# Four gathers of embedding rows, one call site each instead of one for all

## The edit

Token numbers and segments get two buffers, used in turn. IDX moves to the front of the round and needs only that the embedding of two sequences before is done. Each of the four gathers becomes an entry of its own, GET 0 to 3, ahead of the projections Q 0, K 0, Q 1 and K 1; GpSimd issues it only when TensorE has finished the counted step before that projection. The four EMB entries each move one place forward in the list, to the group of entries before.

```diff
-        idx_now = sb("idx_now", [P, TS], I32)
-        seg_now = sb("seg_now", [P, TS])
+        idx_now = sb("idx_now", [P, 2, TS], I32)
+        seg_now = sb("seg_now", [P, 2, TS])
...
-            ("ET", 0, 1), ("ET", 1, 1), ("ML", 0, 0), ("OUT", 1, -1), ("RO", 0, -1),
-            ("S", 0, 0), ("G", 0, 1), ("RT", 1, -1), ("POOLX", 0, 1),
-            ("S", 1, 0), ("PK", 0, 1), ("Q", 0, 1), ("MT", 0, -1), ("RO", 1, -1), ("EMB", 0, 2),
-            ("S", 2, 0), ("K", 0, 1), ("WO", 0, -1), ("WO", 1, -1), ("MT", 1, -1), ("EMB", 1, 2),
-            ("S", 3, 0), ("Q", 1, 1), ("PV", 0, 1), ("WO", 2, -1), ("WO", 3, -1), ("EMB", 2, 2),
-            ("S", 4, 0), ("K", 1, 1), ("O", 0, 0), ("EMB", 3, 2), ("IDX", 0, 3), ("STATS", 0, 2),
+            ("ET", 0, 1), ("ET", 1, 1), ("ML", 0, 0), ("OUT", 1, -1), ("RO", 0, -1), ("IDX", 0, 3),
+            ("S", 0, 0), ("G", 0, 1), ("RT", 1, -1), ("POOLX", 0, 1), ("EMB", 0, 2),
+            ("S", 1, 0), ("PK", 0, 1), ("GET", 0, 3), ("Q", 0, 1), ("MT", 0, -1), ("RO", 1, -1), ("EMB", 1, 2),
+            ("S", 2, 0), ("GET", 1, 3), ("K", 0, 1), ("WO", 0, -1), ("WO", 1, -1), ("MT", 1, -1), ("EMB", 2, 2),
+            ("S", 3, 0), ("GET", 2, 3), ("Q", 1, 1), ("PV", 0, 1), ("WO", 2, -1), ("WO", 3, -1), ("EMB", 3, 2),
+            ("S", 4, 0), ("GET", 3, 3), ("K", 1, 1), ("O", 0, 0), ("STATS", 0, 2),
...
+            def next_task(self, name, k):
+
+                at_ = [x[:2] for x in ORDER].index((name, k))
+                return next(x[:2] for x in ORDER[at_:] if x in self.tasks)
...
-        def gather_rows(pool, bb, t):
+        def gather_rows(pool, bb, par, t, m=None):
             if not (isinstance(bb, int) and bb == 0):
                 pool.wait_ge(s_h0, TS * bb + t - TS + 1)
             pool.wait_ge(s_idx, bb + 1)
+            if m is not None:
+
+                pool.wait_ge(s_misc, m.done(*m.next_task("GET", t)) - 1)
             stand(pool)
             nc.gpsimd.indirect_dma_start(
                 rows[:, t, :], None, ins["tok_table"],
-                bass.IndirectOffsetOnAxis(idx_now[:, t:t + 1], 0)).then_inc(s_rows[t], 16)
+                bass.IndirectOffsetOnAxis(idx_now[:, par, t:t + 1], 0)).then_inc(s_rows[t], 16)
...
-                    elif name == "IDX":
-                        for t in range(TS):
-                            gather_rows(pool, i + rel, t)
+                    elif name == "GET":
+                        gather_rows(pool, i + rel, (r + rel) % 2, k, m)
...
             elif name == "IDX":
-                if not (isinstance(b, int) and b == 0):
-                    dve.wait_ge(s_h0, TS * b)
-                nc.vector.tensor_copy(seg_now[:, :].unsqueeze(2), seg_all[:, :, bass.ds(b, 1)])
-                nc.vector.tensor_copy(idx_now[:, :].unsqueeze(2), idx_all[:, :, bass.ds(b, 1)]).then_inc(s_idx, 1)
-                dve.wait_ge(s_idx, b + 1)
+                if not isinstance(b, int) or b > 1:
+                    dve.wait_ge(s_h0, TS * b - TS)
+                nc.vector.tensor_copy(seg_now[:, par, :].unsqueeze(2), seg_all[:, :, bass.ds(b, 1)])
+                nc.vector.tensor_copy(idx_now[:, par, :].unsqueeze(2), idx_all[:, :, bass.ds(b, 1)]).then_inc(s_idx, 1)
             elif name == "EMB":
                 into = hres[:, (r + rel) % UNROLL, k, 0:D]
+                dve.wait_ge(s_idx, b + 1)
                 dve.wait_ge(s_rows[k], 16 * b + 16)
```

More of the change, by code:

```diff
@@ L580, in _ @@
             for t in range(TS):
-                gather_rows(pool, 0, t)
+                gather_rows(pool, 0, 0, t)
             power0(pool, 0, 0)
             for t in range(TS):
-                gather_rows(pool, 1, t)
+                gather_rows(pool, 1, 1, t)
             def iteration(i, r):
@@ L1064, in chain @@
             dve.wait_ge(s_v, base + CH["n"])
[L1066 to L1070, removed]
         def dve_split(dve, pieces, m_, left, base):
@@ L1128, in dve_item @@
                                                           in1=P16[:, k, :], op0=ALU.mult, op1=ALU.add), base)
-                nc.vector.scalar_tensor_tensor(out=into, in0=D16[:, :], scalar=seg_now[:, k:k + 1],
+                nc.vector.scalar_tensor_tensor(out=into, in0=D16[:, :], scalar=seg_now[:, par, k:k + 1],
                                                in1=into, op0=ALU.mult, op1=ALU.add).then_inc(s_h0, 1)
@@ L1407, in _ @@
             dve_item(dve, None, -3, 1, "IDX", 0, 3, 0)
+            dve_item(dve, None, -2, 2, "IDX", 0, 3, 0)
             for t in range(TS):
@@ L1411, in _ @@
             dve_item(dve, None, -2, 2, "NORM", 0, 2, 0)
-            dve_item(dve, None, -2, 2, "IDX", 0, 3, 0)
             def iteration(i, r, base=0):
```

## The computation

```python
# x: 32 sequences x 512 token numbers, D = 256
seg = lax.cummax((x == 102).astype(int32), axis=1)
h = (tok_table[x] + pos_table[arange(512)] + seg_table[seg]) * sqrt(D)
n = layernorm(h)
Q, K, V, GQ = n @ wq, n @ wk, n @ wv, n @ wgq          # 16 heads of 16; 8 latent heads
GK, GV = mean8(n @ wgk), mean8(n @ wgv)                # 64 latents a sequence
local = softmax(Q K^T / 4, causal, window of 64) V
rem = (softmax(GQ GK^T / 4, causal) GV) @ r_out_w
h = h + (sigmoid(gl) * local + sigmoid(gr) * rem) @ w_out
# then: 8 experts, each takes its 2048 best tokens (exact top-k, one after the other)
h = h + gelu(layernorm(..)[chosen] @ w1[e] + b1[e]) @ w2[e] + b2[e]
```

## The kernel as it stood

| what | before |
|---|---|
| median of 3 runs | 3187.93 us |
| profiled execution: its own time, its span | 3200.23 us, 3198.4 us |
| TensorE (PE) busy | 2834.6 us, 89% |
| VectorE (DVE) busy | 1800.0 us, 56% |
| ScalarE (ACT) busy | 1091.3 us, 34% |
| GpSimd (POOL) busy | 751.2 us, 23% |
| granted TensorE clock, mean of the span | 0.933 |
| gathers of table rows (line 488), on POOL | 128, 124.7 us, 974 ns each |
| the same, issue to landing | 3.6 us median |

### Profiler output for the unedited kernel

One profiled execution on the slowest core, in us unless ns is written; L12 is line 12 of the kernel. 1 busy time (PEld: TensorE's weight loads), 2 busy tenths in 40 slices (PEclk: granted clock), 3 DMA queues, 4 the chain that ended last, 5 costly groups with the idle time before them and its releaser, 6 DMA issues. The chain is left out here.

```text
span 3198.4 us, 82866 instructions
## 1 busy us (share of the span) xinstructions
PE 2834.6 (89%) x32904; PEld 1906.5 (60%) x32904; DVE 1800.0 (56%) x5503; ACT 1091.3 (34%) x1898; POOL 751.2 (23%) x998
## 2 busy tenths in 40 slices
PE   2899989989999989989989999539999999999998
PEld 1566656666666666666666666416666566666666
DVE  4555555555555555555555555577576675666720
ACT  0333233333323323332333333114334343343433
POOL 1012111111211111121112110013443544434443
PEclk9899999899989989998999999759999999999999
DMA  2001000000000000010001000100111101111020
GB/s 65 13 16 27 16 15 22 22 16 15 28 16 15 22 22 15 15 27 18 15 19 25 15 22 9 42 14 27 60 32 61 63 28 63 35 54 64 28 66 27
DMA packets 51568, 93.71 MB, mean 29 GB/s; under 512 B 7980, under 2 KB 36728, under 8 KB 51096
## 3 DMA queue, kind: packets, MB, share of 16 engines
q0 software_dynamic: 18432, 50.36, 5.7%
q1 hardware_dynamic: 32792, 38.52, 3.6%
HBM read 55.29 MB, written 33.55 MB: 28 GB/s over the span
## 5 line engine op out<-in xcount | busy, mean ns | idle before, releaser
L978 PE MATMUL S_ps<-hT,w 128*128 128x512 f32 x1024 | 476.7, 612 | 14.6 <-ACT hT L687 12.1
L991 PE MATMUL O_ps<-w,hid 128*128 128x256 f32 x2048 | 460.3, 379 | 0.0
L991 PEld LDWEIGHTS O_ps<-w,hid 128*128 128x128 f32 x2048 | 383.0, 190 | 62.5 <-issue 15.3
L1095 DVE TENSOR_REDUCE mxL<-S_ps 128x16 f32<-128x2048 f32 x128 | 293.3, 2292 | 182.8 <-PE S_ps L797 182.7
L505 POOL TENSOR_TENSOR dm<-mv 128x2 f32<-128x2 f32 x64 | 18.8, 294 | 1572.4 <-DVE ve L1190 1572.4
L658 ACT ACTIVATE bdV<-M_ps 64x256 f32<-64x256 f32 x256 | 98.9, 386 | 804.3 <-PE M_ps L893 802.7
L625 ACT ACTIVATE PT<-S_ps 128x2048 f32<-128x2048 f32 x128 | 240.4, 1878 | 278.6 <-PE S_ps L765 278.6
L821 PEld LDWEIGHTS O_ps<-bdV,PT 128*64 128x64 f32 x7680 | 294.7, 158 | 65.6 <-issue 62.0
L978 PEld LDWEIGHTS S_ps<-hT,w 128*128 128x128 f32 x1024 | 189.0, 193 | 221.3 <-issue 210.4
L821 PE MATMUL O_ps<-bdV,PT 128*64 128x34 f32 x7680 | 311.6, 243 | 10.4 <-issue 8.1
L698 ACT ACTIVATE hid<-S_ps,b 128x512 f32<-128x512 f32 x256 | 175.3, 687 | 422.6 <-PE S_ps L978 397.7
(11 more groups left out here) (237 smaller groups left out, 4473.4 us busy)
## 6 DMA issues: line engine op xcount, KB each, us to landing
h_rows<-h SPq DMA_DIRECT2D x64, 256.0 KB, 2.1
w<-in_w SPq DMA_DIRECT2D x16, 1024.0 KB, 5.8
rows<-in_tok_table,idx_now POOLq DMA_INDIRECT x128, 3.6
out_rows<-orow,idx_cur POOLq DMA_INDIRECT x128, 2.4
PT<-in_tables SPq DMA_DIRECT2D x1, 1024.0 KB
b<-in_b SPq DMA_DIRECT2D x8, 128.0 KB, 4.7
hrow<-h_rows,idx_next POOLq DMA_INDIRECT x64
hrow<-h_rows,idx_cur POOLq DMA_INDIRECT x64
```

Of the source, the lines that this page charges most:

```text
L978: mm = nc.tensor.matmul(S_ps[:, m % 2, 0:GT * P], w1[:, c, m * P:(m + 1) * P], hT[g % 2][:, c, :], start=c == 0, stop=c == KC - 1)
L991: mm = nc.tensor.matmul(O_ps[:, q % 2, 0:D], hid[:, m, q * P:(q + 1) * P], w2[:, m, :], start=m == 0, stop=m == FC - 1)
L1095: nc.vector.tensor_reduce(mxL[:, k - 6, :], S_ps[:, :, :].rearrange("p g (h n) -> p (g h) n", n=P), AX.X, ALU.max, negate=True).then_inc(s ...
```

## On the chip

Run time went down by 5.1%.

The kernel takes 3025.39 us (3023.16 to 3025.94, four runs) against 3188.49 us before in the same comparison: a ratio of 0.9487, 95% interval 0.9471 to 0.9504. That is 163 us less, faster by 5.1%; the forecast was 3038 us in a range of 2975 to 3105.

What follows compares the result with a forecast made beforehand. The prediction took TensorE, working through small matmuls, to bound the kernel. Of 6.9 us a round lost to gathers, 2.6 would stay; it took 5.0 us won, 30 x 5.0 = 150 us: 3188 - 150 = 3038 us, range 2975 to 3105.

Steps and rivals of the forecast that it cites:

- The main cause: Four gathers leaving GpSimd back to back slow the 32 latent score matmuls behind them on TensorE; about 6.9 us a round.
- The most that can come back: Upper limit of the gain in the first stage: gathers cost about 6.9 us a round, 30 rounds, 207 us in all.
- The 64.3 us: Time between the latent score matmuls' starts in successive rounds with gathers (623.67 to 687.96), against 54.7 us without.
- the residue: Gather cost staying per round: 1.7 us for the fourth, among small matmuls, half that for the third; 2.6 us.
- The last step of the sum: From 6.9 us a round with 2.6 us staying, it claimed to round down to 5.0 us won in a mean round.
- The ceiling: The most that can come back from the gathers: 6.9 us a round, 207 us over 30 rounds.
- the rounding: Setting the gain of a mean round at 5.0 us, called rounding down, for what the other gathers may leave.
- The reason given for the gain: Beside a four-matmul projection TensorE needs few instructions, so delay is hidden; first two gathers hidden nearly whole.
- The rival: Four gathers apart slow TensorE in four places, 2.5 us each instead of 1.7: 3284 us; chance of slower 0.05.

## Afterwards

### Why the prediction was right, and where its steps missed

**The main cause was named rightly.** The gain comes from TensorE no longer being held up by gathers that leave GpSimd on each other's heels. Before, four gathers left GpSimd within 4 us, and the matmuls behind them came in clumps: in the round measured, 32 latent score matmuls took 5.2 us instead of 1.17, and the round 61.8 us instead of 54.9. With all else of the change kept and only the four gathers put together again in the old place, the kernel took 3176.84 us instead of 3025.39: 151 of the 163 us hang on their being apart. The two token buffers and the earlier embedding bring at most the rest.

**The most that can come back was set at 6.9 us a round, 30 rounds, 207 us. That is too much.** It compared the mean of all rounds with gathers with a round without. But the loop's body is four rounds, and every fourth round holds the jump back, which costs by itself. It is seen in the kernel after (timeline, and one window: its limits and length, busy us of PE, PEld, DVE, ACT, POOL with counts, granted clock, DMA share, GB/s):

```profile
590.29 0.44 PE L857 MATMUL M_ps<-cst,rem 128*128 128x128 f32 x2 [0.25 <-ACT gt L669]
593.99 1.96 PE L848 MATMUL M_ps<-cst,xn 128*128 128x128 f32 x8 [3.26 <-issue]
```

```profile
594.00:597.00 3.00, 3.00 (x13) 2.63 (x14) 1.78 (x5) 1.19 (x2) 0.00 (x0) 0.50 0.03 8
```

TensorE does nothing for 3.3 us and goes on at a granted clock of 0.50. The six rounds with a jump take 58.6 to 60.2 us where the others take 54.9. Together they are 28 us over, which stay when the gathers are apart: 207 - 28 = 179 us, and the profiled executions differ by 176 us in that stage. The 64.3 us that the prediction showed between two starts with gathers hold such a jump too. The Trainium skill's page "Runtime: NRT & Kernel Launch", section "Instruction fetch mechanics", says that a taken branch to code outside the two pages at hand must fetch the target's page first. The idle 3.3 us are in keeping with it, and three packets of instructions were moved between 590.5 and 594.5 us; that TensorE waited for them is not shown.

**The step that failed is the residue: 2.6 us a round were to stay, 1.7 for the fourth gather, which falls among small matmuls, and half of that for the third.** It took a quarter of the burst's cost as the price of one gather. The fourth did fall there, 1.5 us ahead of the latent scores, and cost next to nothing: 32 matmuls in 1.17 us. The residue of a usual round is 54.92 us less the 54.65 of a round with no gather, 0.3 us. The cost of a burst does not divide: in this place one gather cost at most 0.1 us, two together 0.8 us more, four together 6.6. In the round measured before, 6.85 us were lost; only 4.1 of them are TensorE held up, and 2.75 are the lower clock after it. The granted clock fell from 1.00 to 0.50 after TensorE had been busy for 1.80 of 3.20 us; with two gathers in the same place it stayed at 1.00.

**The last step of the sum went the wrong way.** 6.9 - 2.6 is 4.3 us a round. The prediction "rounded down" to 5.0, which is up. By 4.3 us it would have said 3188 - 129 = 3059 us, with 3025 measured.

**The misses were of opposite sign.** The ceiling was 28 us too high, the residue kept back 30 x 2.3 = 69 us too much, and the rounding gave 30 x 0.7 = 21 us of that back; 150 us were forecast and 163 measured. The nearness of the number is partly luck.

**The reason given for the gain, that a projection of long matmuls hides a gather, was not what mattered.** With the gathers one by one, 4.3 to 4.9 us apart, and three of them amid the small matmuls of the values, the kernel took 3020.91 us, as good as after. Without the hold to a projection it took 3027.17 us, the same. Only for a burst does the place count: all four together beside the projection Q 0 took 3060.61 us, 1.2 us a round, against 6.6 among the small matmuls.

**The rival, that gathers apart slow TensorE in four places and bring 3284 us, did not come about**: four gathers apart cost 0.3 us a round in the kernel after and 0.5 us amid the small matmuls, against a round with no gather.

**What stays open** is the way by which a burst holds TensorE up. The amount of data is out: with rows of 256 B instead of 1 KB the kernel before still took 3203.79 us. A fetch of instructions is not seen beside the clumps either: between 687 and 693 us the DMA queues moved 177 packets, all of them of the gathers, and of the seven bursts from 313 to 693 us six saw no packet of instructions. The Trainium skill's page "SBUF — State Buffer", section "SBUF: two separate sides", holds that a DMA and a compute engine cannot slow each other at SBUF's ports. The runs do not speak against that, as no run here tests the ports; but a burst of gathers does slow TensorE here (5.2 us instead of 1.17). That instructions reach it late is only argued, from the clumps.

### What to carry to other kernels

When an engine that is fed many short instructions shows clumps with "issue" between them, look at what GpSimd issues at that moment: four gathers back to back cost 6.6 us a round more here than the same four spread over the round, 6 to 8 us apart, and 4.3 to 4.9 us apart was as good within 0.2 us. Spread them by putting other work of GpSimd or the freeing of buffers between them; a hold to a chosen place was not needed here. When a ceiling is taken from rounds with and without a thing, compare rounds of the same kind, and leave the loop's jump out of both.

### What the runs showed of the hardware that was not expected

- The cost of gathers in a row grows faster than their number: at most 0.1 us for one, 0.8 for two and 6.6 for four in the same place, and it does not go by their bytes.
- Part of it is paid after the gathers are over: TensorE at a granted clock of 0.50 for some 10 us behind 3.2 us of broken work, though it was busy without a pause in nearly all of them; the stretch of S 6 and V, 74 matmuls, took 6.01 us instead of 5.02.
- A burst can also delay the engine that waits for TensorE. With the four gathers beside Q 0, ScalarE started 1.2 us after the end of its matmuls by the profile, where it started 0.1 us after without a burst. In one round of before, VectorE began 1.9 us after the last latent score matmul (626.35 + 0.48 = 626.83); the profile names no engine for this wait, so its cause is open:

```profile
626.35 0.48 PE L780 MATMUL S_ps<-bdK,Gt 32*128 32x128 f32 x2 [0.24 <-issue]
...
628.76 2.29 DVE L1086 TENSOR_REDUCE mxR<-S_ps 128x32 f32<-128x2048 f32 x1 [4.44 <-remote]
```

- The jump back of a loop costs this kernel 3.7 to 5.3 us, with 3.3 to 3.7 us in which TensorE is idle.
